# Order of the first tile's transposes, eight row buffers and a later wait for constants in a pairwise-interaction tower

**Profiler page.** One profiled execution on the slowest core, in us unless ns is written; L12 is line 12 of the kernel. 1 busy time (PEld: TensorE's weight loads), 2 busy tenths in 40 slices (PEclk: granted clock), 3 DMA queues, 4 the chain that ended last, 5 costly groups with the idle time before them and its releaser, 6 DMA issues.

```text
span 1048.8 us, 11423 instructions
## 1 busy us (share of the span) xinstructions
PE 907.0 (86%) x4592; PEld 284.9 (27%) x4592; DVE 586.6 (56%) x500; ACT 139.8 (13%) x209; POOL 485.1 (46%) x518
## 2 busy tenths in 40 slices
PE   0224698769887999999999999999999999999998
PEld 0101122213222233322222333233222333322222
DVE  0002465546563744677677554776777536787860
ACT  0001020002020202200200221200202021101001
POOL 6774566456564553456556524566465440000000
PEclk9986899889997999999999999999999999999999
DMA  9310011001110100011101100111111000000000
GB/s 339 99 26 17 20 22 25 17 20 21 38 24 17 21 18 13 16 21 23 38 21 23 23 11 15 20 23 23 36 22 22 15 17 3 1 1 18 1 1 0
DMA packets 21018, 29.60 MB, mean 28 GB/s; under 512 B 9188, under 2 KB 9316, under 8 KB 20840
## 3 DMA queue, kind: packets, MB, share of 16 engines
q0 software_dynamic: 16384, 16.81, 8.2%
q1 hardware_dynamic: 4576, 12.07, 3.2%
q10 hardware_dynamic: 8, 0.01, 0.0%
HBM read 27.79 MB, written 1.06 MB: 28 GB/s over the span
## 4 chain that ended last, share of the span: by engine, by line
PE 82%; another core or an unknown queue 9%; issue 3%; DVE 2%; ACT 1%; SPq 1%; DMA 1%; DVEq 0%; ACTq 0%
PE y L495 44%; PE acc L509 23%; PE y L538 5%; PE spin L481 3%; PE y L553 3%; DVE prod L452 2%; PE spin L520 1%; DMA w_sb<-w 1%; SPq L288 1%; PE y L543 1%; PE y L562 1%; ACT xt L329 1%; SPq L293 0%; ACT h L377 0%
## 5 line engine op out<-in xcount | busy, mean ns | idle before, releaser
L452 DVE TENSOR_TENSOR prod<-y,xt 128x1024 f32<-128x1024 f32 x496 | 586.0, 1220 | 429.0 <-PE y L495 261.7
L274 POOL DMA_INDIRECT rows<-tbl,ids_sb x512 | 484.4, 946 | 380.0 <-PE spin L481 199.7
L495 PE MATMUL y<-xt,kw 64*128 64x512 f32 x1984 | 512.4, 631 | 78.0 <-ACT xt L329 31.7
L509 PE MATMUL acc<-prod,ones_strip 128*32 128x512 f32 x1984 | 272.1, 620 | 19.2 <-issue 15.5
L495 PEld LDWEIGHTS y<-xt,kw 64*128 64x128 f32 x1984 | 173.0, 190 | 377.3 <-issue 327.2
L329 ACT COPY xt<-spin 128x512 f32<-128x512 f32 x64 | 37.5, 586 | 562.8 <-PE spin L481 359.9
L509 PEld LDWEIGHTS acc<-prod,ones_strip 128*32 128x32 f32 x1984 | 39.4, 108 | 213.3 <-issue 183.3
L481 PE MATMUL spin<-ident,rows 128*128 128x128 f32 x256 | 45.4, 304 | 37.4 <-DMA rows<-tbl,ids_sb 27.4
L538 PE MATMUL y<-h_in,w_sb 128*128 128x512 f32 x128 | 57.1, 599 | 0.7 <-ACT h_in L358 0.7
L481 PEld LDWEIGHTS spin<-ident,rows 128*128 128x128 f32 x256 | 29.1, 150 | 93.6 <-issue 82.8
L538 PEld LDWEIGHTS y<-h_in,w_sb 128*128 128x128 f32 x128 | 23.7, 190 | 34.2 <-issue 30.1
(11 more groups left out here) (19 smaller groups left out, 37.1 us busy)
## 6 DMA issues: line engine op xcount, KB each, us to landing
rows<-tbl,ids_sb POOLq DMA_INDIRECT x512
kw<-pair_k SPq DMA_DIRECT2D x14, 512.0 KB, 6.3
w_sb<-w SPq DMA_DIRECT2D x1, 1024.0 KB
sums<-z_sums SPq DMA_DIRECT2D x4, 256.0 KB
w_sb<-w SPq DMA_DIRECT2D x1, 512.0 KB
z_in<-sums SPq DMA_DIRECT2D x8, 64.0 KB
kw<-pair_k SPq DMA_DIRECT2D x1, 384.0 KB
ids_sb<-ids SPq DMA_DIRECT2D x1, 256.0 KB, 2.7
```

The lines of the kernel that those rows point to most:

```text
L274: pool.indirect_dma_start(out=rows[:, s, c, h, :], out_offset=None, in_=tables[f], in_offset=bass.IndirectOffsetOnAxis(ap=ids_sb[:, t, c * ...
L452: nc.vector.tensor_tensor(prod[:, n % PROD_SLOTS, :, :], y_banks[u % Y_SLOTS][:, :, :], x, ALU.mult).then_inc(y_read, 1)
L495: last = nc.tensor.matmul(y[:, h, :], kw[part, d, :], xt[part, slot_of(t, units[h][0] // 2), :], start=True, stop=True)
L509: last = nc.tensor.matmul(acc[32 * q:32 * q + 32, :], ones_strip[:, 30 - 2 * s:62 - 2 * s], prod[:, (N_STEPS * t + u // 2) % PROD_SLOTS, u ...
```

**Starting point.**

| | before |
|---|---|
| median time | 1063.41 us |
| the profiled execution's own time | 1050.54 us |
| span of that execution | 1048.8 us |
| TensorE busy in the span | 907.0 us (86%) |
| VectorE busy | 586.6 us (56%) |
| GpSimd busy | 485.1 us (46%) |
| ScalarE busy | 139.8 us (13%) |

**Computes.**

```python
e = jnp.stack([tbl_0[ids[:, 0]], ..., tbl_31[ids[:, 31]]], axis=1)   # (2048, 32, 64)
z = jnp.sum(e, axis=-1)
outer = jnp.einsum('bpd,pde,bpe->bp', e[:, II, :], kernels, e[:, JJ, :])   # 496 pairs
h = jnp.concatenate([z, outer, dense_ctx], axis=1)                   # (2048, 544)
h = jnp.maximum(h @ W_top1 + b_top1, 0.0)
h = jnp.maximum(h @ W_top2 + b_top2, 0.0)
y = h @ W_top3
```

**Patch.** Three things change. There are eight row buffers in place of four. The order of the work is given by step and no longer by group of two steps: in the first tile couples 9 to 14 are transposed three steps ahead of the step that needs them first, couple 15 nine steps ahead of the inner steps of the last set, the second tile's first eight couples every five steps up to the tile's end, and the row sums are made eight steps before the end of the tile (before: after step 81); the later tiles keep nearly their old order. ScalarE waits for the biases and the last weights at its first use of them and not at its start.

```diff
@@ -10,7 +10,7 @@
 TILE = 512
 TILES = BATCH // TILE
 ROWSETS = TILE // P
-GATHER_SLOTS = 4
+GATHER_SLOTS = 8
 XT_SLOTS = 24
 FIRST_EXTRA = XT_SLOTS
 EXTRAS = 4
@@ -96,50 +96,58 @@
     return out
 
 
-FIELDS_GROUP = 40
+def first_step_of_couple(k):
+    return min(d for d, (kind, a, _) in enumerate(STEPS) if kind == "pair" and a >= k)
+
+
+AHEAD = XT_SLOTS - COUPLES
+FIELDS_STEP = {0: N_STEPS - 8}
+MLP_STEPS = (8, 16, 24, 32)
+
+
+def first_tile_work():
+
+    work = {d: [] for d in range(N_STEPS)}
+    for k in range(COUPLES):
+        d = first_step_of_couple(k)
+        work[d if k <= 8 else d - 3 if k < COUPLES - 1 else step_at("inner", SETS - 1, 0) - 9].append(("transpose", 0, k))
+    for s, d in enumerate((first_step_of_couple(4), step_at("inner", 1, 0) - 6, step_at("inner", 2, 0) - 8,
+                           step_at("inner", SETS - 1, 0) - 7)):
+        work[d].append(("extra", 0, s))
+    for j in range(AHEAD):
+        work[N_STEPS - 5 * (AHEAD - j)].append(("transpose", 1, j))
+    return work
+
+
+def later_tile_work(t):
+
+    work = {d: [] for d in range(N_STEPS)}
+    for j in range(COUPLES):
+        n = COUPLES * t + AHEAD + j
+        if n < COUPLES * TILES:
+            work[j * N_STEPS // COUPLES + 2].append(("transpose", *divmod(n, COUPLES)))
+    for d, what in zip(MLP_STEPS, (("mlp1", t - 1, 0), ("mlp1", t - 1, 1), ("mlp2", t - 1, 0), ("mlp3", t - 1, 0))):
+        work[d + GROUP].append(what)
+    work[6].append(("extra", t, 0))
+    for s in range(1, SETS):
+        work[step_at("inner", s - 1, 2) + 10].append(("extra", t, s))
+    return work
 
 
 def plan(t):
 
-    at = {g: [] for g in range(N_GROUPS)}
-    if t == 0:
-        before_step = {}
-        ahead = 8
-        for k in range(ahead + 1):
-            first = min(d for d, (kind, a, _) in enumerate(STEPS) if kind == "pair" and a >= k)
-            before_step.setdefault(first, []).append(("transpose", 0, k))
-        for j in range(1, 16):
-            at[12 + 3 * j].append(("transpose", *divmod(ahead + j, COUPLES)))
-    else:
-        before_step = {}
-        for j in range(16):
-            n = COUPLES * t + 8 + j
-            if n < COUPLES * TILES:
-                at[j * N_GROUPS // 16].append(("transpose", *divmod(n, COUPLES)))
-    if t > 0:
-        for g, what in zip((4, 8, 12, 16), (("mlp1", t - 1, 0), ("mlp1", t - 1, 1), ("mlp2", t - 1, 0),
-                                         ("mlp3", t - 1, 0))):
-            at[g].append(what)
-    at[FIELDS_GROUP].append(("fields", t, 0))
-    for s in range(SETS):
-        if t == 0 and s == 0:
-            before_step.setdefault(step_at("pair", 4, 0), []).append(("extra", t, s))
-        elif t == 0:
-            at[step_at("inner", s, 0) // GROUP - 4].append(("extra", t, s))
-        elif s == 0:
-            at[2].append(("extra", t, s))
-        else:
-            at[step_at("inner", s - 1, 2) // GROUP + 4].append(("extra", t, s))
+    work = first_tile_work() if t == 0 else later_tile_work(t)
+    work[FIELDS_STEP.get(t, 82)].append(("fields", t, 0))
     order = []
-    for g in range(N_GROUPS):
-        for d in range(GROUP * g, GROUP * g + GROUP):
-            order += before_step.get(d, [])
-            order.append(("step", t, d))
-        if g > 0:
-            order.append(("sum", t, g - 1))
-        elif t > 0:
-            order.append(("sum", t - 1, N_GROUPS - 1))
-        order += at[g]
+    for d in range(N_STEPS):
+        order += work[d]
+        order.append(("step", t, d))
+        if d % GROUP == GROUP - 1:
+            g = d // GROUP
+            if g > 0:
+                order.append(("sum", t, g - 1))
+            elif t > 0:
+                order.append(("sum", t - 1, N_GROUPS - 1))
     if t == TILES - 1:
         order.append(("sum", t, N_GROUPS - 1))
         order += [("mlp1", t, 0), ("mlp1", t, 1), ("mlp2", t, 0), ("mlp3", t, 0)]
@@ -367,7 +375,10 @@
 
             def read_mlp1(t, pair):
                 u = y_use("mlp1", t, pair)
-                if t > 0 and pair == 0:
+                if t == 0 and pair == 0:
+
+                    act.wait_ge(small_loaded, 48)
+                elif pair == 0:
 
                     act.wait_ge(y_full, y_use("mlp2", t - 1, 0) + 1)
 
@@ -402,7 +413,6 @@
                 act.wait_ge(mlp_read, mlp_uses_through(u))
                 act.dma_start(out[0:1, t * TILE:(t + 1) * TILE], y_sb[:]).then_inc(out_stored, 16)
 
-            act.wait_ge(small_loaded, 48)
             for what, t, n in PLAN:
                 if what == "transpose":
                     copy_couple(t, n)
```

**Outcome.** Slower: a run takes 5.8% more time than it did.

| | before | after |
|---|---|---|
| median time, ten runs each | 1058.81 us (1047.55 to 1068.64) | 1117.64 us (1114.57 to 1119.85) |
| ratio | 1 | 1.0581, 95% interval 1.0539 to 1.0623 |
| profiled execution's own time | 1050.54 us | 1121.02 us |
| its span | 1048.8 us | 1119.2 us |
| TensorE busy | 907.0 us (86%) | 912.0 us (81%) |

The account below looks back on a forecast made before the run. The prediction took TensorE to bound the kernel once the first tile, where it idles, is over. It took 23 of 53 us (38 us idle, some 15 us low clock) off 1063 us: 1040 us, range 1000 to 1085 us.

Parts of the forecast that it names:

- I expect the front to stay much as it is: First tile, 37 to 94 us, TensorE busy 11.3 of 57 us: claimed to stay about the same after the change.
- the order of the work up to the ninth couple is unchanged: Start of the first tile: claimed the change leaves the work's order there alone; eight couples could be there at about 86 us.
- rows were not what the front waited for: First tile's front: claimed waiting for gathered rows explains little of TensorE's idling; a couple's eight gathers take 10.0 us.
- the front's slow hand-over: First tile: ScalarE copied a couple at 59.8 us and the next only at 93.4 us, released by something the profile cannot name.
- A forecast gain of 23 us from a GpSimd that runs further ahead: Behind the front: with eight buffers transposes find their rows and the tile waits less; 23 of 53 us won.
- 38 us of TensorE's idle time between 132 and 360 us: First tile behind the front: 30.5 us idle plus 7.2 us, part of the 53 us from which the gain was taken.
- 15 us of low clock: Behind the front: granted clock of 0.93 and 0.87 adds some 15 us, part of the 53 us.
- The way to a slower kernel: First tile: GpSimd unbroken to about 134 us instead of 84 us, slow front some 40 us longer, 1103 us; slower by over 2%: 0.22.
- ScalarE's early wait for the constants: Kernel start: constants awaited until 29 us claimed to cost nothing, since the third couple's gathers end only at 33.6 us.

**Why the prediction was wrong.**

**The main cause.** GpSimd's gathers without a pause, one couple of eight in 10.0 us, hold up the signals that TensorE's results are ready: these come out about 11.2 us apart, VectorE and ScalarE wait for them, TensorE waits for VectorE and ScalarE, and it is busy some 5 us of 25. Eight buffers let GpSimd keep that rate for 13 couples, from 3.8 to 133.7 us, where four buffers had stopped it after 8, at 83.6 us. The new order transposes couples in quick succession towards the end of the first tile, eight between 278.8 and 322.9 us, 44.1 / 7 = 6.3 us apart. That frees buffers faster than they fill and let GpSimd run flat out once more, from 313.8 to 373.5 us. With the buffers alone on the old order the kernel was 3.9% slower than before, with the new order on four buffers 2.2%, with both 5.8%. When GpSimd was made to begin couples only some 13.3 us apart, the changed kernel came down from 5.8% over the kernel before to 1.1%, although the couples of the first tile, from the second one on, were then gathered later than without the pause. With the same pauses the kernel before took 1055.39 us and the changed kernel 1063.80 us: 0.8% apart, where without them they are 5.8% apart. That it is the gathers, and how they are paced, is shown by these runs; whether the rate or the length of the pauses counts is not, since both changed together.

**The step that failed: "I expect the front to stay much as it is".** The prediction reasoned that the order of the work up to the ninth couple is unchanged and that rows were not what the front waited for. Both hold: TensorE waited for rows only 4.5 us from 37 to 400 us before the change and 4.3 us after it. But the front's slow hand-over, rightly seen and put down to something that the profile does not name, was taken for a property of the start. It lasted as long as the gathers ran without a pause, and some 10 us more: in the kernel before they stopped at 83.6 us and the fifth couple was copied at 93.4 us. With eight buffers they ran on to 133.7 us, and the fifth couple was copied at 112.4 us instead of 93.4 us, the sixth at 156.2 instead of 106.1.

**A forecast gain of 23 us from a GpSimd that runs further ahead.** The prediction took it out of 53 us, 38 us of TensorE's idle time between 132 and 360 us and 15 us of low clock, on the ground that a transpose would then find its rows. But no wait for rows lay there. Of the 30.5 us that TensorE idled from 132 to 320 us in the kernel before, the profile puts none down to rows; the largest part was for VectorE's products (total us, times, longest):

```profile
PE y L495 <- DVE prod L452: 18.7, 7, 7.8
```

What was gained is 6 us: from 240 to 320 us, with full buffers, GpSimd began 36 gathers where it had begun 54 before, and TensorE was busy 76.4 us at full clock, where it had 70.6 us. The term left out its other side: a buffer that is freed early is filled early, so that the second run without a pause followed, and TensorE was busy 11.6 us of the 40 us from 320 us on, where it had 32.8 before.

**The way to a slower kernel.** The prediction named it in one sentence, against its own step above: stalls end when GpSimd pauses, and eight buffers let it run to the thirteenth couple, to about 134 us (133.7 us measured), which would cost 40 us and give 1103 us. That is the mechanism that the runs showed. With the eight buffers alone the kernel took 1111.99 us, 43.4 us over the 1068.63 us of the kernel before on the same chip. The rest, up to the 58.8 us of the whole change, goes with the second run of gathers, from 313.8 to 373.5 us, which that sentence did not see. A slower kernel got a chance of 0.22. The trace of before had what it took to raise it: VectorE's idle time of 7.25 us to 230.6 us ended after GpSimd's gathers had ended at 227.8 us, and the long front after a stop at 83.6 us.

**Right:** that ScalarE's early wait for the constants cost nothing. With the later wait ScalarE copies the first couple at 19.7 instead of 29.0 us, and the third, which the first step needs, at 36.4 instead of 36.3 us. No run changed this alone.

**The granted clock** went with the idle time. It averaged 0.60 of 2.4 GHz from 37 to 94 us, near the lower level of 1.2 GHz, where TensorE was busy 10.8 us of 57; it was 1.00 from 240 to 320 us, where it was busy 76.4 us of 80.

**What to carry to other kernels.**

More buffers are more than a place to wait: they decide how fast the producer may go, and a producer off the critical path can hurt the engine on it by how densely it issues. Before you count on saving a wait, find it in the trace: here TensorE waited for rows 4.5 us, and 23 us were to be won from them. Look at what stops a stall as well as at what the stalled engine waits for: if it ends each time a third engine pauses, count that engine's instructions per window beside the stalled engine's busy time, and test by slowing it down. A pause that is too short proves little; here 11.4 us from couple to couple left the changed kernel 4.7% slower than the one before, 13.3 us only 1.1%.

**What the runs showed of the hardware.**

Gathers issued by GpSimd without a pause, 26 GB/s and 14% of the DMA engines' time, stretched the hand-over from TensorE to VectorE and ScalarE to about 11.2 us a signal (VectorE's products at 353.10 and 364.30 us). Signals the other way were not late: TensorE went on 0.05 us after ScalarE's copy of 112.36 us had ended. The delay outlasts the gathers: after those that ended at 133.7 us VectorE's products came in quick succession only 15.8 us later, after those that ended at 373.5 us 7.6 us later. TensorE was busy 5.7 us of 25 with 20 gathers begun and 24.4 us with 16; with 18 it was 15.8, 23.0 and 24.6 us in three kernels, so the count in a window does not settle it. By bytes there was room, since 339 GB/s went through in the first slice of the span before the change.

The Trainium skill's page "SBUF — State Buffer", under "Who interferes with whom", says of the ports of SBUF that only the pair shared by VectorE and GpSimd causes contention and that TensorE and ScalarE never wait on anyone. That pair alone does not explain what these traces show: ScalarE's copy at 112.36 us came 55.41 us after its last work, held up like VectorE's products, and both by a signal of TensorE. What happened at the ports no run here shows.

What passes these signals on, and why a stream of gathers slows it, stays open. No run here separated GpSimd's making of descriptors from the DMA engines' moving and signalling, nor the rate of the gathers from the length of the pauses between them, nor tried gathers of other sizes.
